# Expert stage of a fused attention and mixture-of-experts layer: weight offsets, order of matmuls and place of the row tags

**Trace summary.** The page is one execution under the profiler, slowest core; times in us unless marked ns, Lnnn a source line. Parts: engine busy times, 40 slices in busy tenths (PEclk is TensorE's granted clock), DMA queues, the critical chain, the costliest instruction groups (busy, mean ns, idle before and its releaser), DMA issues.

```text
span 260.1 us, 5209 instructions
## 1 busy us (share of the span) xinstructions
PE 227.3 (87%) x1420; PEld 192.5 (74%) x1420; DVE 165.5 (64%) x658; ACT 119.0 (46%) x304; POOL 133.2 (51%) x175
## 2 busy tenths in 40 slices
PE   7699989989989999989969688999999999999700
PEld 2278878879879878869848387878878877799700
DVE  2690457456846887686784466656566565169994
ACT  2324532751670854192023346666666666420343
POOL 0068695684653027877773006455565565504650
PEclk9979999999999999999989979999999999999975
DMA  6933853330200002223462404544544451079224
GB/s 167 378 108 118 267 162 115 83 99 23 83 0 4 0 19 84 78 103 108 141 199 93 122 20 135 149 127 132 150 150 136 130 156 71 4 234 401 95 81 161
DMA packets 21580, 31.76 MB, mean 122 GB/s; under 512 B 3248, under 2 KB 14257, under 8 KB 21556
## 3 DMA queue, kind: packets, MB, share of 16 engines
q1 hardware_dynamic: 17264, 21.44, 26.9%
q0 software_dynamic: 3456, 8.45, 9.3%
q10 hardware_dynamic: 836, 1.58, 1.8%
HBM read 19.72 MB, written 12.78 MB: 125 GB/s over the span
## 4 chain that ended last, share of the span: by engine, by line
PE 62%; DVE 15%; DMA 7%; issue 7%; POOL 6%; ACT 2%; SPq 1%; DVEq 0%; ACTq 0%; POOLq 0%
PE bank L341 17%; PE bank L343 13%; PE bank L342 13%; POOL x_slots L1344 5%; PE bank L591 4%; PE bank L396 3%; PE bank L382 3%; PE bank L454 3%; DMA k_sb<-in_batt 2%; DVE x L1251 2%; DVE stat L1262 2%; PE bank L612 2%; DMA k_sb<-y_pairs 1%; PE bank L410 1%; PE bank L359 1%
## 5 line engine op out<-in xcount | busy, mean ns | idle before, releaser
L1378 POOL DMA_INDIRECT y_pairs<-x_t,dst x40 | 39.4, 985 | 46.9 <-DVE dst L1202 24.5
L341 PE MATMUL bank<-wf_hi,ot_hi 128*128 x120 | 41.7, 347 | 5.6 <-DVE xt_raw L1056 1.7
L1344 POOL DMA_INDIRECT x_slots<-x,slot x32 | 32.4, 1013 | 24.3 <-DVE slot L1094 15.0
L343 PE MATMUL bank<-wf_hi,ot_lo 128*128 x120 | 34.2, 285 | 0.0
L342 PE MATMUL bank<-wf_lo,ot_hi 128*128 x120 | 34.1, 284 | 0.0
L341 PEld LDWEIGHTS bank<-wf_hi,ot_hi 128*128 128x128 f32 x120 | 23.1, 192 | 13.7 <-issue 13.1
L341 PE MATMUL bank<-x1t_hi,wf_hi 128*128 128x512 f32 x64 | 26.9, 420 | 2.4 <-DVE xt_raw L1056 2.4
L342 PE MATMUL bank<-x1t_lo,wf_hi 128*128 128x512 f32 x64 | 26.0, 406 | 0.0
L343 PE MATMUL bank<-x1t_hi,wf_lo 128*128 128x512 f32 x64 | 25.8, 404 | 0.0
L1202 DVE SCALAR_TENSOR_TENSOR dst<-o_sb,te_f 128x1 f32 (+1 forms) x40 | 8.8, 219 | 24.2 <-ACT ot_hi L829 24.2
L1328 POOL TENSOR_TENSOR wf_lo<-stage,wf_hi 128x512 fp32r<-128x512 f32 x18 | 23.2, 1290 | 1.4
(11 more groups left out here) (190 smaller groups left out, 624.9 us busy)
## 6 DMA issues: line engine op xcount, KB each, us to landing
o_sb<-x_slots SPq DMA_DIRECT2D x40, 129.5 KB, 2.1
stage<-in_wffn SPq DMA_DIRECT2D x18, 256.0 KB, 2.8
x<-in_x SPq DMA_DIRECT2D x4, 512.0 KB, 7.6
out<-x SPq DMA_DIRECT2D x8, 256.0 KB, 2.1
x_slots<-fill SPq DMA_DIRECT2D x9, 129.5 KB, 3.1
x<-in_watt SPq DMA_DIRECT2D x4, 256.0 KB, 6.2
xt_raw<-in_xT ACTq DMA_DIRECT2D x2, 512.0 KB, 4.0
wa_hi<-y_pairs SPq DMA_DIRECT2D x2, 512.0 KB, 6.7
```

Of the source, the lines that this page charges most:

```text
L341: mm(o, w_hi, m_hi, start=start, stop=False, **more)
L343: return mm(o, w_lo, m_hi, start=False, stop=stop, **more)
L1344: pool.indirect_dma_start(out=x_scat, out_offset=bass.IndirectOffsetOnAxis(ap=slot[:, j, t:t + 1], axis=0), in_=x1[:, t, :], in_offset=Non ...
L1378: pool.indirect_dma_start(out=y_scat, out_offset=bass.IndirectOffsetOnAxis(ap=dst[:, j:j + 1], axis=0), in_=ey[:, u, :], in_offset=None, b ...
```

**Old kernel.**

- time, median of 3: 260.55 us
- profiled execution, its own time: 262.0 us
- its span: 260.1 us
- TensorE (PE) busy, share of the span: 227.3 us, 87%
- TensorE weight loads (PEld) busy: 192.5 us, 74%
- VectorE (DVE) busy: 165.5 us, 64%
- ScalarE (ACT) busy: 119.0 us, 46%
- GpSimd (POOL) busy: 133.2 us, 51%
- PE busy in 200 to 210 us, in the expert stage: 9.54 of 10 us, granted clock 1.00
- DVE, ACT, POOL busy there: 6.11, 6.51, 5.31 us

**Task.**

```python
x = layernorm(x + attention(x, ...))        # linear attention, 4 x 512 tokens, width 256
h = x.reshape(-1, 256)
probs = softmax(h @ w_gate)                 # 8 experts, the best 2 of each token
topk_w, topk_ids = top_k(probs, 2); topk_w = topk_w / sum(topk_w)
gu = einsum('th,ehf->etf', h, w_gate_up)    # f = 256: gate 128, up 128
eo = einsum('eti,eih->eth', silu(gate) * up, w_down)
routed = sum of the token's two experts, weighted by topk_w
shared = silu_and_mul(h @ w_sh_gate_up) @ w_sh_down
out = layernorm(x + routed + shared)
```

**Change tried.** TensorE gets offsets into the weights, four tiles' at once in four registers, in place of a packed word of expert numbers, and VectorE makes them in one operation in place of six. Gate-up and down begin with the matmuls of the high part and wait for the low part only ahead of the matmuls that read it. VectorE makes the tags of a tile at the end of its step, and SyncE's refill of a ring buffer waits for the tags in place of the low part.

```diff
@@ load_tile (SyncE)
-                    sp.wait_ge(S["xe_lo_out"], j - RING + 1)
+                    sp.wait_ge(S["dst_out"], 2 * (j - RING + 1))
@@ TensorE
-            def experts_of(q):
-
-                word = pe.value_load(te_i[0:1, bass.ds(q, 1)], min_val=0, max_val=(1 << (E_BITS * WORD_TILES)) - 1)
-                return [(word >> (E_BITS * n)) & (NE - 1) for n in range(WORD_TILES)]
+            def weights_of(q):
+
+                tiles = te_i[0:1, RING - 1 + q * RING:RING - 1 + (q + 1) * RING]
+                _, at = nc.values_load_multi_w_load_instructions(
+                    tiles, engines=[mybir.EngineType.PE], min_val=0, max_val=(NE - 1) * EX_W,
+                    skip_runtime_bounds_check_because="tile_rows holds the expert's number at NE - 1")
+                return at
+
+            def e_gate_up(j, u, at):
+                pe.wait_ge(S["xe_hi_out"], j + 1)
+                o = bank[u % 2][:, 0:2 * IM]
+                n = [bass.ds(at + (EX + k * 2 * IM), 2 * IM) for k in range(KD)]
+                for k in range(KD):
+                    mm(o, xe_hi[:, u % 2, k, :], wf_hi[:, n[k]], start=k == 0, stop=False)
+                    mm(o, xe_hi[:, u % 2, k, :], wf_lo[:, n[k]], start=False, stop=False)
                 pe.wait_ge(S["xe_lo_out"], j + 1)
-                o = bank[u % 2][:, 0:2 * IM]
                 for k in range(KD):
-                    n = slice(k * 2 * IM, (k + 1) * 2 * IM)
-                    last = split3(o, xe_hi[:, u % 2, k, :], xe_lo[:, u % 2, k, :], ex_hi[:, bass.ds(e, 1), n],
-                                  ex_lo[:, bass.ds(e, 1), n], k == 0, k == KD - 1)
+                    last = mm(o, xe_lo[:, u % 2, k, :], wf_hi[:, n[k]], start=False, stop=k == KD - 1)
                 last.then_inc(S["egu_mm"], 1)
...
-            def e_down(j, u, e):
+            def e_down(j, u, at):
+                pe.wait_ge(S["he_hi_out"], j + 1)
+                o = bank[5 + u % 2][:, 0:D]
+                n = bass.ds(at + (EX + KD * 2 * IM), D)
+                mm(o, he_hi[:, u % 2, :], wf_hi[:, n], start=True, stop=False)
+                mm(o, he_hi[:, u % 2, :], wf_lo[:, n], start=False, stop=False)
                 pe.wait_ge(S["he_lo_out"], j + 1)
-                split3(bank[5 + u % 2][:, 0:D], he_hi[:, u % 2, :], he_lo[:, u % 2, :],
-                       ex_hi[:, bass.ds(e, 1), KD * 2 * IM:], ex_lo[:, bass.ds(e, 1), KD * 2 * IM:],
-                       True, True).then_inc(S["ey_mm"], 1)
+                mm(o, he_lo[:, u % 2, :], wf_hi[:, n], start=False, stop=True).then_inc(S["ey_mm"], 1)
...
             for i in range(NT // RING - 1):
-                experts = experts_of(i + 1)
                 for v in range(RING):
                     s = i * RING + (v + 2)
                     e_transposed(s + 2, v, i + 2)
-                    e_gate_up(s + 1, (v + 3) % RING, experts[v + 2])
+                    e_gate_up(s + 1, (v + 3) % RING, at[RING - 1] if v == 0 else coming[v - 1])
+                    if v == 0:
+                        coming = weights_of(i + 1)
                     e_h_transposed(s, (v + 2) % RING)
-                    e_down(s - 1, (v + 1) % RING, experts[v])
-            experts = experts_of(WORDS - 1)
+                    e_down(s - 1, (v + 1) % RING, at[v + 1] if v < RING - 1 else coming[0])
+                at = coming
@@ VectorE
-            def tile_words():
...
+            def tile_offsets():
+
+                v.tensor_scalar(te_i[:, :], te_f[0:1, :], float(EX_W), None, ALU.mult).then_inc(S["te_out"], 1)
...
                     e_x_lo(s + 2, w)
                     e_h(s + 1, (w + 3) % RING)
                     e_h_lo(s, (w + 2) % RING)
+                    e_tags(s + 2, w)
```

More of the change, by code:

```diff
@@ L47 @@
 RING = 4
[L49 to L52, removed]
+NTW = NT + 2 * RING
 C_ID, C_BLK = 0, P
@@ L134, in build @@
         dst = sb("dst", [P, NT], U32)
-        te_w = sb("te_w", [1, WORDS])
-        te_i = sb("te_i", [1, WORDS], I32)
+        te_i = sb("te_i", [1, NTW], I32)
         b_raw = k_sb[:, 0:3, :].rearrange("p a d -> p (a d)")
@@ L592, in e_transposed @@
                 last.then_inc(S["xt_e_mm"], 1)
-            def experts_of(q):
-                word = pe.value_load(te_i[0:1, bass.ds(q, 1)], min_val=0, max_val=(1 << (E_BITS * WORD_TILES)) - 1)
-                return [(word >> (E_BITS * n)) & (NE - 1) for n in range(WORD_TILES)]
-            ex_hi, ex_lo = (o[:, EX:].rearrange("p (e n) -> p e n", e=NE) for o in (wf_hi, wf_lo))
-            def e_gate_up(j, u, e):
+            def weights_of(q):
[11 more added lines that the diff above has]
+                    mm(o, xe_hi[:, u % 2, k, :], wf_lo[:, n[k]], start=False, stop=False)
                 pe.wait_ge(S["xe_lo_out"], j + 1)
-                o = bank[u % 2][:, 0:2 * IM]
                 for k in range(KD):
-                    n = slice(k * 2 * IM, (k + 1) * 2 * IM)
-                    last = split3(o, xe_hi[:, u % 2, k, :], xe_lo[:, u % 2, k, :], ex_hi[:, bass.ds(e, 1), n],
-                                  ex_lo[:, bass.ds(e, 1), n], k == 0, k == KD - 1)
+                    last = mm(o, xe_lo[:, u % 2, k, :], wf_hi[:, n[k]], start=False, stop=k == KD - 1)
                 last.then_inc(S["egu_mm"], 1)
@@ L612, in e_h_transposed @@
                 nc.tensor.transpose(bank[2 + u % 2][:, 0:P], eh[:, u % 2, :], ident).then_inc(S["eht_mm"], 1)
-            def e_down(j, u, e):
+            def e_down(j, u, at):
[4 more added lines that the diff above has]
+                mm(o, he_hi[:, u % 2, :], wf_lo[:, n], start=False, stop=False)
                 pe.wait_ge(S["he_lo_out"], j + 1)
-                split3(bank[5 + u % 2][:, 0:D], he_hi[:, u % 2, :], he_lo[:, u % 2, :],
-                       ex_hi[:, bass.ds(e, 1), KD * 2 * IM:], ex_lo[:, bass.ds(e, 1), KD * 2 * IM:],
-                       True, True).then_inc(S["ey_mm"], 1)
+                mm(o, he_lo[:, u % 2, :], wf_hi[:, n], start=False, stop=True).then_inc(S["ey_mm"], 1)
             pe.wait_ge(S["te_out"], 1)
             pe.wait_ge(S["wf_split"], 2 * NCH)
-            expert0, expert1, expert2 = experts_of(0)[RING - 1:]
+            at = weights_of(0)
             e_transposed(0, 0, 1)
@@ L626, in _ @@
             pe.wait_ge(S["sh_out"], (NB - 1) * CS + 2)
-            e_gate_up(0, 0, expert0)
+            e_gate_up(0, 0, at[0])
             e_transposed(2, 2, 1)
-            e_gate_up(1, 1, expert1)
+            e_gate_up(1, 1, at[1])
             e_h_transposed(0, 0)
             e_transposed(3, 3, 1)
-            e_gate_up(2, 2, expert2)
+            e_gate_up(2, 2, at[2])
             e_h_transposed(1, 1)
             pe.wait_ge(S["sres_out"], TB)
-            e_down(0, 0, expert0)
+            e_down(0, 0, at[0])
             for i in range(NT // RING - 1):
-                experts = experts_of(i + 1)
                 for v in range(RING):
@@ L642, in _ @@
                     e_transposed(s + 2, v, i + 2)
-                    e_gate_up(s + 1, (v + 3) % RING, experts[v + 2])
+                    e_gate_up(s + 1, (v + 3) % RING, at[RING - 1] if v == 0 else coming[v - 1])
+                    if v == 0:
+                        coming = weights_of(i + 1)
                     e_h_transposed(s, (v + 2) % RING)
-                    e_down(s - 1, (v + 1) % RING, experts[v])
-            experts = experts_of(WORDS - 1)
+                    e_down(s - 1, (v + 1) % RING, at[v + 1] if v < RING - 1 else coming[0])
+                at = coming
             for s in range(NT - 2, NT + 1):
                 if s + 1 < NT:
-                    e_gate_up(s + 1, (s + 1) % RING, experts[s - NT + RING])
+                    e_gate_up(s + 1, (s + 1) % RING, at[(s + 1) % RING])
                 if s < NT:
                     e_h_transposed(s, s % RING)
-                e_down(s - 1, (s - 1) % RING, experts[s - NT + 2])
+                e_down(s - 1, (s - 1) % RING, at[(s - 1) % RING])
             pe.wait_ge(S["he_lo_out"], NT)
@@ L1191, in _ @@
             shared_h(2, 0)
-            tile_words()
+            tile_offsets()
             shared_lo(2, 0)
@@ L1200, in e_x_lo, with e_tags @@
                 dve.wait_ge(S["xe_hi_out"], j + 1)
+                v.tensor_tensor(xe_lo[:, u % 2, :, :],
+                                bank[(4, 7)[u % 2]][:, 0:KD * P].rearrange("p (k n) -> p k n", k=KD),
+                                xe_hi[:, u % 2, :, :].bitcast(F32), ALU.subtract).then_inc(S["xe_lo_out"], 1)
+            def e_tags(j, u):
                 v.scalar_tensor_tensor(dst[:, bass.ds(j, 1)], xg[:, u, D + 1:D + 2], te_f[:, bass.ds(j + (RING - 1), 1)],
@@ L1205, in e_x_lo @@
                                        xg[:, u, D + 2:DT], ALU.is_equal, ALU.add).then_inc(S["dst_out"], 1)
-                v.tensor_tensor(xe_lo[:, u % 2, :, :],
-                                bank[(4, 7)[u % 2]][:, 0:KD * P].rearrange("p (k n) -> p k n", k=KD),
-                                xe_hi[:, u % 2, :, :].bitcast(F32), ALU.subtract).then_inc(S["xe_lo_out"], 1)
```

(4 more changed lines are left out.)

**Outcome.** Change in run time: -3.3%.

The kernel after the change takes 251.0 us (median of four runs, 250.07 to 253.12) where the kernel before takes 260.58 us (259.0 to 262.83): a ratio of 0.967, with a 95% interval of 0.962 to 0.971. The profiled execution took 253.12 us, and its span is 251.0 us.

The account below looks back on a forecast made before the run. TensorE was taken to set the pace in the expert loop; about 8 us from steps plus half a microsecond from the first tiles, less about 1 us for loads, gave 253 us, 248 to 259.5 in 8 of 10 cases.

Parts of the forecast that it names:

- The hole: Ahead of gate-up in each expert-loop step: 0.30 us of TensorE idleness, closed by starting from the high parts.
- Its size: Per step of the expert loop, 0.2 to 0.25 us of the 0.30 won, over some 37 steps: about 8 us.
- Register work behind the wait: Ahead of gate-up: low part ready at 208.52, then weight-address work with the array empty until the weight load at 208.85.
- The tags: In VectorE's step: moving the tags makes the low part 0.26 us earlier, which then has four matmuls of cover.
- The fetch: On TensorE: four register loads replace one packed word per four tiles, giving back perhaps 0.1 us a round, about 1 us.
- The refill: SyncE's tile refill waits for tags, nearly a microsecond later; with a ring of four, nearly fills the shorter steps without exceeding them.
- The sum: Whole kernel: about 8 us from steps, about half a microsecond from the first two tiles, about 1 us given back.
- the first tiles: The first two tiles, where everything waits in a chain: about half a microsecond more gained.
- The rival that would have made the kernel slower: TensorE's sequencer: register loads and offset additions stall longer than the hole, or refills come late: 264 us; slower by over 1% 0.08.

**Why the prediction was right.**

The main cause of the gain, 9.6 us between the medians: gate-up no longer waits for VectorE's low part. With the order of the matmuls in gate-up and down changed and nothing else, the kernel took 248.9 us against 259.87 us on the same chip, as much as the whole change.

- **The hole.** The prediction said that each step holds a hole of 0.30 us ahead of gate-up, because the wait for the low part ends last and address work follows it with the array empty, and that starting from the high parts closes it. The traces agree: the step went from 1.72 to 1.39 us; with only the order changed, gate-up starts up to 0.34 us before its low part is made, and the register work for its addresses runs under the down matmuls. The issue time ahead of the gate-up's first weight load fell from 13.1 to 1.9 us. Strictly, the array was still finishing the transposes, which last to 208.79 by their modelled end; what was missing was the next weight load, until 208.85.
- **Its size.** I counted 0.2 to 0.25 us won in each step. A step without a fetch won 0.33 us in the pair shown, 0.32 us on average. In the pair shown all of it lies between the start of the transposes and gate-up's first weight load, 0.44 us before and 0.11 us after: the whole hole closed, and not two thirds of it.
- **What made the hole.** "Register work behind the wait" was right, and it can be split. With the offsets fetched ready to use but the old order kept, gate-up followed the low part by 0.13 us in place of 0.33 us, so two unpacking operations were 0.2 us of it. Yet that kernel took 259.91 us, no change: the three steps of a round without a fetch fell to 1.61 us on average, and the step with the longer fetch rose to 2.66 us. The Trainium skill, "Perfetto Trace Analysis", section "Sequencer Loop", says that engine instructions are pushed into a queue and wait there, while control instructions are executed by the sequencer in ucode. The program and the trace agree with it: the wait stood on a register operation, and each such operation came between the end of the wait and the weight load.
- **The tags.** I added 0.26 us of an earlier low part as more cover. Moving the tags alone gave 253.2 us against 259.87 us, so it is a cure of the same wait; on top of the new order it gave nothing that shows: 250.82 us with the tags put back ahead of the low part, 251.0 us with them last.
- **The fetch.** I spoke of four register loads in place of one, for 0.1 us more a round, about 1 us. It is one load of four registers, and the trace has it at 1.17 us (median) where the load of one packed word took 0.44 us: this term was too small. What it costs the stage against the packed word is not settled: 60.8 against 59.2 us, while two traces of one and the same program lie 2.2 us apart. What I did not see is that either fetch holds TensorE up once the hole no longer hides it. The packed fetch made its step 0.08 us longer than the others before, and 0.41 us longer with only the order changed. With the fetch taken out of the loop the stage is 2.7 us shorter with packed words and 3.7 to 5.4 us with offsets, 0.3 to 0.6 us a round.
- **The refill.** I said that refills behind the tags, nearly a microsecond later, would nearly fill the step without exceeding it. The tags end 0.7 us behind the low part. TensorE waited twice for a tile in 160 to 210 us, 1.1 us in all, and not at all with the tags put first again; but a second trace of the program after the change showed no such wait either, and with no fetch in the loop it waited three times, 1.9 us, with the tags first too. So a few refills did come late, in some traces, and the place of the tags is not shown to decide it.
- **The sum.** The stage lost 7.5 us in the profiled pair. The prediction had 8 us from the steps and half a microsecond from the first tiles, less 1 us for the fetch: 7.5 us as well, and that they are equal is in part luck. In the loop the 24 steps without a fetch won 7.8 us, the 8 with one lost 2.4 us, two waits for a tile among it, and the start and the end of the stage gave 2.2 us. The 2 us by which the median lies below the 253 us of the forecast are not traced to a cause.

The rival that would have made the kernel slower, a sequencer stalled for longer than the hole, was half there: the stall exists, 0.52 us in the step looked at, but in one step of four and not in all.

**What to carry to other kernels.**

Where an operand comes in a high and a low part, issue the matmuls of the part that is ready first, and put the wait ahead of the matmul that reads the late part; here that took the late part's maker off the path, and small work ahead of it cost nothing that showed. Look at what instruction a wait stands on: here each register operation behind it put off the next weight load by 0.1 us. Fetch run-time values in few words, ahead of the loop, behind matmuls that are already issued: eleven packed words, 1.66 us of loading, were covered by such matmuls and took the kernel to 247.01 us, while forty ready offsets at that place, 10 to 11 us of loading, cost about as much as they saved.

**What the runs showed of the hardware.**

- **A load of registers on TensorE costs by the word.** One word took 0.30 us (median, with the order alone changed), four took 1.0 to 1.25 us in the kernel after, twenty 4.7 to 5.8 us in two loads ahead of the stage. Eleven packed words in one load took 1.66 us, 0.15 us a word where the offsets took 0.24 us or more; why they are cheaper stays open. The Trainium skill, "DMA: Bandwidth & Descriptors", section "Latency and other measured facts", gives a floor of some 600 ns for a `tensor_load`; the trace's TENSOR_LOAD of one word took half of that, and here the measurement decides.
- **Such a load runs beside matmuls already issued, and holds up those behind it.** Ten loads of four words began at 136.1 us, while matmuls kept starting until 139.6, and ended at 147.2; the next matmul came at 147.25, after 7.3 us of idleness. Two loads of twenty took 10.0 us and left 6.1 us of idleness, and placed between two units of matmuls, 10.7 us and 5.9 us.
- **A lower clock came behind the long idleness.** Behind those 7.3 us the granted clock is 0.60 from 148 to 152 us, near the lower of TensorE's two levels (1.2 of 2.4 GHz), and a shared matmul takes 0.63 us in place of 0.40. The kernel after shows it too, behind waits of 2.6 and 0.7 us for its first tiles: 0.63 from 144 to 148 us.
- **Traces of the same program differ.** Two profiled runs of one program had stages of 60.8 and 58.6 us, one with two waits for a tile from 160 to 210 us and the other with none. Differences of 1 to 2 us between single traces are not told apart here.
